# Two context splits moved by one unit, and the order of small and large transfers on SyncE's queue changed

### What does this kernel compute?

```python
x = x + xattn(layernorm(x), ctx, ctx, mask, wq, bq, wk, bk, wv, bv, wo, bo)
# xattn: scores = qh @ kh.T / sqrt(32); masked to -1e9; softmax; @ vh; @ wo.T + bo
x = x + ffn(layernorm(x), Wg, W1, W2, W3)
# ffn: each expert takes its 1024 best tokens, silu(xg @ W1) * (xg @ W3) @ W2, weighted, added back
```

### What was edited?

Context tiles 2 and 3 are split in unit 3, one after each exponential of the second key tile, and no longer both in unit 2 after the maxima's high part; GpSimd's remainder for them moves along. On SyncE the mask load (unit 2) and the stores of the normalised tokens and of the first router half (unit 6) are issued behind the maxima's rows, not ahead of them. The high row is sent when it is written, without waiting for the low one.

```diff
             def stack_max(unit, u):
                 par, q0 = (u // 2) % 2, (u % 2) * QW
-                sp.wait_ge(mx_split, 2 * unit + 2)
                 for row, src in ((0, mx_hi), (1, mx_lo)):
+                    sp.wait_ge(mx_split, 2 * unit + 1 + row)
                     sp.dma_start(qs[ROWS_MAX + row:ROWS_MAX + row + 1, par, :, q0:q0 + QW].bitcast(F32),
                                  src.bitcast(F32)).then_inc(mx_rows, 16)
...
-                    if u == 2 and not last:
-                        load_keep(b + 1)
                     if u == 6:
                         if not last:
                             stack_row(b + 1, 0)
-                        if not first:
-                            store_xn(b - 1)
-                            store_router(b - 1, 0)
...
                     if not (last and u == UNITS - 1):
                         stack_max(unit + 1, (u + 1) % UNITS)
+                    if u == 2 and not last:
+                        load_keep(b + 1)
+                    if u == 6 and not first:
+                        store_xn(b - 1)
+                        store_router(b - 1, 0)
...
                     exponentials(unit, 1, 0)
+                    if u == 3 and not last:
+                        split_ctx(b + 1, 2, None)
                     exponentials(unit, 1, 1)
+                    if u == 3 and not last:
+                        split_ctx(b + 1, 3, None)
...
-                    if u in (1, 2) and not last:
+                    if u == 1 and not last:
                         for t in range(2):
-                            split_ctx(b + 1, 2 * (u - 1) + t, jobs_done(b, first, last, "k", 3))
+                            split_ctx(b + 1, t, jobs_done(b, first, last, "k", 3))
...
                     if u == 3 and not last:
                         keep_from_mask(b + 1)
+                        ctx_rest(b + 1, 2)
+                        ctx_rest(b + 1, 3)
                     add_up(unit, 0)
                     if "a" in table[u] and table[u]["a"][0] == "k":
                         k_rest(group(b, table[u]["a"][1]))
-                    if u in (1, 2) and not last:
-                        ctx_rest(b + 1, 2 * u - 2)
-                        ctx_rest(b + 1, 2 * u - 1)
+                    if u == 1 and not last:
+                        ctx_rest(b + 1, 0)
+                        ctx_rest(b + 1, 1)
                     add_up(unit, 1)
```

### Where does the old version spend its time?

One profiled execution on the slowest core, in us unless ns is written; L12 is line 12 of the kernel. 1 busy time (PEld: TensorE's weight loads), 2 busy tenths in 40 slices (PEclk: granted clock), 3 DMA queues, 4 the chain that ended last, 5 costly groups with the idle time before them and its releaser, 6 DMA issues. The chain is left out here.

```text
span 3154.0 us, 51258 instructions
## 1 busy us (share of the span) xinstructions
PE 2873.6 (91%) x17729; PEld 2193.3 (70%) x17729; DVE 1781.5 (56%) x2246; ACT 1288.5 (41%) x2200; POOL 1521.1 (48%) x994
## 2 busy tenths in 40 slices
PE   5899999999999999999999972299999999999998
PEld 3667766666676666776677741188888888888887
DVE  3666666666676676666666656634353434435331
ACT  2555555555554555555555532012232222222221
POOL 2677677777676777767777663011111111111111
PEclk8899999999999999999999986599999999999999
DMA  4455445545445545544554413113232332313221
GB/s 154 111 152 156 130 134 149 158 126 150 143 132 151 148 119 161 156 127 140 146 164 122 142 58 114 47 24 91 53 107 53 83 86 70 93 40 106 57 57 20
DMA packets 147341, 349.34 MB, mean 111 GB/s; under 512 B 16241, under 2 KB 17521, under 8 KB 140977
## 3 DMA queue, kind: packets, MB, share of 16 engines
q1 hardware_dynamic: 132784, 312.98, 33.9%
q0 software_dynamic: 14336, 33.56, 5.9%
HBM read 227.33 MB, written 117.70 MB: 109 GB/s over the span
## 5 line engine op out<-in xcount | busy, mean ns | idle before, releaser
L837 DVE TENSOR_REDUCE mx<-ps_max 128x2 f32<-128x1024 f32 x512 | 626.7, 1224 | 418.8 <-PE ps_max L496 418.8
L670 ACT ACTIVATE probs<-ps_exp 128x512 f32<-128x512 f32 x1024 | 608.4, 597 | 499.8 <-PE ps_exp L507 487.3
L984 POOL TENSOR_TENSOR psumk<-psumk,probs 128x1024 f32<-128x1024 f32 x256 | 611.8, 2390 | 16.3 <-ACT probs L670 1.8
L1666 POOL DMA_INDIRECT out<-y,idx_out x64 | 102.8, 1606 | 922.7 <-DVE y L1562 746.2
L984 POOL TENSOR_TENSOR psumk<-probs 128x1024 f32<-128x1024 f32 x128 | 304.4, 2378 | 438.8 <-PE ps_av L535 408.7
L507 PEld LDWEIGHTS ps_exp<-qs,ks 100*128 100x128 f32 x2048 | 373.2, 193 | 188.6 <-ACT probs L670 75.7
L507 PE MATMUL ps_exp<-qs,ks 100*128 100x256 f32 x2048 | 442.1, 299 | 64.3 <-ACT probs L670 41.3
L1420 PE MATMUL ps_h<-exT_hi,ew_hi 128*128 128x512 f32 x1024 | 402.3, 393 | 1.5 <-DVE exT_lo L1538 1.5
L1420 PE MATMUL ps_h<-exT_lo,ew_hi 128*128 128x512 f32 x1024 | 399.7, 390 | 0.0
L1420 PE MATMUL ps_h<-exT_hi,ew_lo 128*128 128x512 f32 x1024 | 399.4, 390 | 0.0
L496 PE MATMUL ps_max<-ks,qs 98*128 98x512 f32 x1024 | 342.9, 417 | 39.4 <-DVE mx L837 32.7
(11 more groups left out here) (203 smaller groups left out, 4904.9 us busy)
## 6 DMA issues: line engine op xcount, KB each, us to landing
qs<-q_parts SPq DMA_DIRECT2D x192, 256.0 KB, 4.7
ks<-k_parts SPq DMA_DIRECT2D x192, 256.0 KB, 6.6
w_stage<-in_weights SPq DMA_DIRECT2D x48, 1024.0 KB, 4.8
tok<-in_x SPq DMA_DIRECT2D x32, 1024.0 KB, 6.4
k_parts<-k_st SPq DMA_DIRECT2D x64, 512.0 KB, 2.9
q_parts<-q_st SPq DMA_DIRECT2D x64, 512.0 KB, 6.1
ctx_f<-in_ctx SPq DMA_DIRECT2D x64, 256.0 KB, 7.7
out<-tok SPq DMA_DIRECT2D x64, 256.0 KB, 6.2
```

What stands on the lines that cost most here:

```text
L670: nc.scalar.activation(probs[:, kt, h, :], ps_exp[:, h, :], ACT.Exp, scale=SCALE).then_inc(exp_done, 1)
L837: nc.vector.tensor_reduce(out=mx[:, :, pair], in_=ps_max[:, :, :], axis=AX_X, op=ALU.max).then_inc(max_done, 1)
L984: nc.gpsimd.tensor_tensor(out=psumk[:, :, :], in0=probs[:, 0] if step == 0 else psumk[:, :, :], in1=probs[:, step + 1], op=ALU.add).then_i ...
L1666: pool.indirect_dma_start(out=out, out_offset=bass.IndirectOffsetOnAxis(ap=idx_out[:, i:i + 1], axis=0), in_=y[:, i % HTT, :], in_offset=N ...
```

### How long did it take before?

| | before |
|---|---|
| time, median of 3 runs | 3161.39 us (3160.74 to 3165.25) |
| the profiled execution's own time | 3155.77 us |
| its span in the trace | 3154.0 us |
| TensorE (matmul) busy | 2873.6 us, 91% |
| VectorE busy | 1781.5 us, 56% |
| GpSimd busy | 1521.1 us, 48% |
| ScalarE busy | 1288.5 us, 41% |
| mean granted TensorE clock | 0.958 of full |

### Faster or slower?

The edit saved 1.7% of the run time.

| | before | after |
|---|---|---|
| median (4 runs each) | 3161.06 us | 3105.69 us (3103.96 to 3111.42) |
| ratio | | 0.9827, 95% interval 0.981 to 0.9845 |
| span of the profiled execution | 3154.0 us | 3103.5 us |
| attention (start of the span to the first transfer of the experts' stage) | 1917.91 us | 1864.98 us |
| mean granted TensorE clock | 0.958 | 0.964 |

The kernel is 55 us faster. Of the 50.5 us between the two spans all lies in attention (52.9 us shorter; the experts' stage is 2.4 us longer).

What follows compares the result with a forecast made beforehand. In attention TensorE was taken as nearly never idle except before a unit's first score matmuls, waiting for ScalarE or the maxima's rows. Terms of 0.8, 0.7 and 0.8 sum to 2.3 us in 15 batches, 35 us: 3126 us, 3083 to 3150.

Steps and rivals of the forecast that it cites:

- idle time 0.8: Start of the fourth unit: of TensorE's 2.60 us wait, 0.8 us a batch was counted as saved.
- clock 0.7: Behind the fourth unit's stall: granted clock of 0.50 costs about another 1.5 us, of which 0.7 was counted as saved.
- eighth unit 0.8 us: Before unit 7 (counted from 0): the store of normalised tokens no longer stands ahead of the rows, say 0.8 us.
- Two gates, not one: Fourth unit's start: ScalarE's wait goes, but the maxima's rows lie in the same queue behind context, q's spill and mask.
- When the rows land: Fourth unit, one batch: spill lands at 909.6; with the mask behind them, rows near 909.1 (an estimate), against restart at 909.86.
- The residual load does not slip: Slower case: later store delays the residual load, whose bias add precedes GpSimd's sums; 2 us a batch over gain, 3190; slower 0.04.
- The early high row: Maxima's rows on SyncE's queue: sending the high row sooner gains nothing where the queue is full.

### Why was the prediction right in its mechanism and short by a third in size?

The main cause is shown: at the start of the fourth unit of each batch TensorE waited for ScalarE, which waited for the last two context tiles. Moving the two splits to the unit after, and the mask load behind the maxima's rows (the small transfer that the scores also wait for), cut that idle time from 2.43 to 1.12 us and, with it, nearly all the half-clock stretches behind it; the fourth unit went from 17.74 to 14.89 us. The second cause is the store of the normalised tokens, which stood ahead of the rows of the eighth unit: 15.57 to 14.46 us. The two terms are 2.85 and 1.11 us a batch; with units 0 (0.26 shorter, chance of one batch) and 1 (0.42 longer) the batch is 3.81 us shorter. The whole is 55 us; 35 were forecast (2.3 us a batch), in a range of 3083 to 3150 that holds the measured 3105.69. All three terms of the forecast (idle time 0.8, clock 0.7, eighth unit 0.8 us) were too small, at 1.31, 1.43 and 1.11 us measured; none made up for another. A batch was counted at 112.6 us; the mean of 14 is 113.49, and no term hangs on it.

- **Two gates, not one.** The prediction said that ScalarE's wait would give way to one for the rows, held in SyncE's queue. Right: with the splits moved alone, the gain was 17 us and the idle time was 1.86 us a batch, all of it named to the rows. With the order moved alone the gain was 24 us and the idle time stayed at 2.34 us, named to ScalarE. Both together, with the high row still sent late, gained 53 us against the same runs of the kernel before, so on top of the other part the splits are worth 29 us and the order 36. That this is more than 17 + 24 = 41 us fits two gates; the 12 us between them are not far outside the runs' spread (intervals of some 7 and 8 us for the two parts).
- **When the rows land: a term that was mis-sized.** The prediction took the idle time to be gained from one batch. There the 512 KB spill of q, which lies ahead of the rows in the queue, landed 0.28 us before TensorE restarted; the rows were put 0.5 us ahead of that landing, an estimate without a working, which gave 0.8 us. The place of the rows was about right: in the kernel after, where they alone hold the scores, these start 0.39 us before the spill's landing on average. The batch was not a usual one: over 14 batches of the kernel before, the spill landed 0.85 us before the restart. The two make 1.24 us; 1.31 were measured (2.43 less 1.12). The parts of it: with ScalarE's wait gone and the mask still ahead the idle time was 1.86 us, so 0.6 us were hidden between the two gates, and the mask ahead cost 0.65 us (1.86 against 1.21, the high row late in both). A gate that is hidden by a later one has a time of its own, and the restart tells only its upper bound.
- **The clock.** Of the 1.5 us that the half clock costs behind a stall, half was counted (0.7). The clock dropped in 12 of 14 fourth units before and in 1 of 14 after; a fourth unit took 17.99 us with a drop and 16.19 without (only two of these), 1.81 us; with the order changed alone it was 17.76 against 15.96 us, in 8 and 6 units. 12/14 of 1.81 less 1/14 of 1.64 (16.41 against 14.77 after) is 1.43 us a batch. This term was short by half; with the 1.31 us of idle time it makes 2.74 of the 2.85 us by which the fourth unit fell.
- **Unit 7.** 0.8 us were forecast for the store that no longer stands ahead; the wait of 0.89 us vanished and the unit fell by 1.11.
- **The residual load does not slip.** That the later store would delay the residual load, and with it the sums, was the way to a slower kernel. The store took 4.6 us from issue to landing instead of 8.3 (medians), and the load was issued 6.98 us into the eighth unit, against 6.95 before, and landed at 13.33 against 13.11 (means of 14 batches).
- **The early high row** was said to gain nothing; with it undone the kernel took 3106.26 us against 3105.69.
- **Unit 1** grew from 13.65 to 14.07 us; its rows lie behind the load of the next batch's tokens (1024 KB) and two context tiles. It was not forecast. It is 13.71 us with the high row sent late and 13.93 with the splits alone, so no one part explains it. Two of the 14 batches (12.71 to 14.00 us, 13.64 to 15.53) make half of the difference; the rest stays open.

That the remaining 1.12 us were the queue's was then shown by moving the last big transfer: with the 512 KB spill of q behind the rows too, the idle time was 0.14 us (0.11 of it named to the rows), no fourth unit lost its clock, and the kernel took 3085.38 us. The Trainium skill, DMA: Bandwidth & Descriptors, section "Queues, rings and completion order", states that the transfers issued on SyncE's queue share one ring on each DMA engine, that descriptors are consumed in ring order, and that a completion's semaphore lands only after every earlier write of that engine. By that rule the 4 KB of a row wait for the earlier writes of the DMA engines that they run on, and not for the last byte of all that lies ahead. The trace agrees: with the spill ahead, the scores start between 1.36 us before its landing and 0.57 after. Which engines the rows ran on no run here shows. Nor do the runs tell the order in the ring from the mere absence of other traffic, since what is issued behind the rows also starts later; the rows on another engine's queue would tell, and that was not run.

### What carries over to other kernels?

Where a small transfer is waited for by the bottleneck engine, look at what the same queue was given in the microseconds ahead of it; loads and stores that nobody waits for yet can be issued behind it, and 256 KB ahead cost 0.65 us here. When a stall names one releaser, work out from issue times and landings when the next one would have released it, and treat the restart as a bound only: a part of a change that lifts one of two gates shows less alone. Take such times from many batches, not from one: the one read here had 0.28 us between the spill's landing and the restart, the mean was 0.85. Count the half-clock stretch behind a stall with the stall: it was as large as the stall's own saving (1.43 and 1.31 us a batch).

### What was not expected of the hardware?

The length of a stall alone did not decide whether the clock dropped. With the order alone changed, an idle time of 2.37 us was followed by a granted clock of 1.00; with the splits alone, 1.94 us by 0.88 in the stretch of the stall and 0.66 over the four microseconds behind it. In the kernel before, 2 of 14 fourth units kept the full clock with 2.4 us of idle time, and 12 lost it with 2.1 to 2.6 us. Over the kernels the share of drops went with the mean idle time only roughly: 12 of 14 at 2.43 us, 8 at 2.34, 10 at 1.86, 2 at 1.21, 1 at 1.12, none at 0.14. So one batch's trace can't price such a stall; many have to be counted.
